# Expert gates of a two-layer model: from selection matmuls to a DMA through DRAM

### What is the reference?

```python
def _L0_ffn_ref(x, ...):                     # E = 4, TOPK = 2
    all_out = _experts_mlp(x, eW1, eb1, eW2, eb2, eW3, eb3)
    shared = _shared_mlp(x, sW1, sb1, sW2, sb2, sW3, sb3)
    gates = jax.nn.softmax(x @ gW + gb, axis=-1)
    topv, topi = jax.lax.top_k(gates, TOPK)
    topw = jax.nn.softmax(topv, axis=-1)
    sel = jnp.take_along_axis(all_out, topi[:, :, None, :], axis=-1)
    return shared + jnp.sum(sel * topw[:, :, None, :], axis=-1)

def _L1_ffn_ref(x, gate_w, gate_b, w1, b1, w2, b2, gamma, beta):   # E = 16, K = 2
    gate_logits = x @ gate_w + gate_b
    topk_vals, topk_idx = jax.lax.top_k(gate_logits, K)
    topk_w = jax.nn.softmax(topk_vals, axis=-1)
    h = jax.nn.relu(jnp.einsum('bsh,ehf->bsef', x, w1) + b1)
    expert_out = jnp.einsum('bsef,efh->bseh', h, w2) + b2
    sel = jnp.take_along_axis(expert_out, topk_idx[:, :, :, None], axis=2)
    moe = jnp.sum(topk_w[..., None] * sel, axis=2)
    y = x + moe
    ...                                       # layer norm of y

h = _L0_tok_ref(x, ...)                       # A: convolution and gate
h = h + _L0_attn_ref(_layernorm(h), ...)      # B: causal attention without softmax
h = h + _L0_ffn_ref(_layernorm(h), ...)       # C: 4 experts and a shared one
h = h + _L1_attn_ref(_layernorm(h), ...)      # D: attention in windows of 64
h = h + _L1_ffn_ref(_layernorm(h), ...)       # E: 16 experts
```

### What was edited?

The gates are no longer split in two parts. The turned gates (16 rows or 4 rows of 468) are stored by DMA into a DRAM tensor and read back, each row to 64 partitions, into w_all. The selection matmuls, the split on ACT and POOL, and ACT's eviction of E's pairs are gone. DVE adds the bias and multiplies in one operation from PSUM, and E's pairs take turns in banks 6 and 7. Room for w_all in SBUF comes from h_all, which becomes a ring of 8 groups. The issuing engine's list is now in ORDER too.

```diff
+RING = 8
-EXACT = {"sel_c": E0 * F, "sel_e": E1 * F, "query": 128, "rel": NH1 * WS}
+EXACT = {"query": 128, "rel": NH1 * WS}
...
     "act": (
...
-        "E.expert_out.0 D.flip.1 E.expert_in.2 E.expert_out.1 B.zed.2 E.expert_in.3 D.score.2 E.expert_out.2 "
+        "D.flip.1 E.expert_in.2 B.zed.2 E.expert_in.3 D.score.2 "
...
+    "sp": (
+        "E.spread.0 A.load.0 C.spread.0 E.store.0 "
+    ),
...
-        h_all = sb("h_all", [128, B * F])
+        h_all = sb("h_all", [128, max(RING * GF, NSPLIT + NEXACT)])
...
-        w_parts = {s: sb(f"w_parts{s}", [128, G * 2 * NE[s]], F32R) for s in NE}
-        w_feats = {s: sb(f"w_feats{s}", [128, N], F32R) for s in NE}
+        w_feats = {s: sb(f"w_feats{s}", [128, N]) for s in NE}
+        w_rows = {s: nc.dram_tensor(f"w_rows{s}", (NE[s], N), F32) for s in NE}
+        w_all = {s: sb(f"w_all{s}", [128, NE[s] // 2 * N]) for s in NE}
...
+            def spread(n, it, s, k):
+
+                sp.wait_ge(w_feats_made[s], n(s))
+                sp.dma_start(w_rows[s].ap(), w_feats[s][0:NE[s], :]).then_inc(w_kept[s], 16)
+                sp.wait_ge(w_kept[s], n(s, 16))
+                rows = w_rows[s].ap().rearrange("(j i) t -> i j t", i=2)
+                for i in range(2):
+                    sp.dma_start(w_all[s][64 * i:64 * i + 64, :].rearrange("f (j t) -> f j t", t=N),
+                                 rows[i].unsqueeze(0).to_broadcast([64, NE[s] // 2, N])).then_inc(w_spread[s], 16)
+
+            run(sp, "sp", {"load": load, "store": store, "spread": spread})
...
             def weights(n, it, s, k):                                  # pe
-                m = 2 * NE[s]
+                m = NE[s]
                 if s == C_:
                     pe.wait_ge(h1_made, n(C_, 4, 3))
-                pe.wait_ge(w_lo_made[s], n(s))
+                else:
+                    pe.wait_ge(e_weighted[0], n(E_, 4, 0))
+                pe.wait_ge(weight_made[s], n(s))
...
             def h2(n, it, s, p):                                       # pe
                 if p == 0:
                     pe.wait_ge(h1_made, n(C_, 4))
+                else:
                     pe.wait_ge(w_feats_made[C_], n(C_))
-                else:
-                    pe.wait_ge(relu2_made[0], n(C_))
                 for i in range(2):
-                    last = mm(bank[0][64 * i:64 * i + 64, 0:N], pl("w2c", (2 * p + i) * F, F),
+                    last = mm(bank[p][64 * i:64 * i + 64, 0:N], pl("w2c", (2 * p + i) * F, F),
                               hid1[:, (2 * p + i) * N:(2 * p + i + 1) * N], start=True, stop=True)
-                if p == 1:
-                    pe.wait_ge(h2_made[0], n(C_))
-                mm(bank[1][:, 0:N], ex("sel_c", p * 128, 128), w_feats[C_][:, :], start=True,
-                   stop=True).then_inc(h2_psum[p], 1)
+                last.then_inc(h2_psum[p], 1)
...
             def expert_out(n, it, s, j):                               # pe
                 if j == 0:
                     pe.wait_ge(w_feats_made[E_], n(E_))
+                elif j == 1:
+                    pe.wait_ge(e_weighted[1], n(E_, 4, 0))
                 else:
-                    pe.wait_ge(e_weighted[(j - 1) % 2], n(E_, 4, (j - 1) // 2 + 1))
-                mm(bank[6][:, 0:N], ex("sel_e", j * 128, 128), w_feats[E_][:, :], start=True, stop=True)
+                    pe.wait_ge(e_weighted[j % 2], n(E_, 4, j // 2))
                 for i in range(2):
                     e = 2 * j + i
                     pe.wait_ge(e_relu[e % 4], n(E_, 4, e // 4 + 1))
-                    last = mm(bank[7][64 * i:64 * i + 64, 0:N], pl("w2e", e * F, F), hid_e[e % 4][:, :],
+                    last = mm(bank[6 + j % 2][64 * i:64 * i + 64, 0:N], pl("w2e", e * F, F), hid_e[e % 4][:, :],
                               start=True, stop=True)
                 last.then_inc(e_out[j % 2], 1)
...
             def h2(n, it, s, p):                                       # dve
+                dve.wait_ge(w_spread[C_], n(C_, 32))
                 dve.wait_ge(relu2_made[p], n(C_))
-                v.tensor_tensor(hid2[:, p * N:(p + 1) * N], hid2[:, p * N:(p + 1) * N], bank[1][:, 0:N], ALU.mult).then_inc(h2_made[p], 1)
+                v.tensor_tensor(hid2[:, p * N:(p + 1) * N], hid2[:, p * N:(p + 1) * N],
+                                w_all[C_][:, p * N:(p + 1) * N], ALU.mult).then_inc(h2_made[p], 1)
...
             def expert_out(n, it, s, j):                               # dve
-                dve.wait_ge(e_taken[j % 2], n(E_, 4, j // 2 + 1))
-                v.tensor_tensor(pair_out[j % 4][:, :], pair_out[j % 4][:, :], bank[6][:, 0:N], ALU.mult)\
-                    .then_inc(e_weighted[j % 2], 1)
+                dve.wait_ge(e_added[j % 2], n(E_, 4, max(j // 2 - 1, 0)))
+                if j == 0:
+                    dve.wait_ge(w_spread[E_], n(E_, 32))
+                dve.wait_ge(e_out[j % 2], n(E_, 4, j // 2 + 1))
+                v.scalar_tensor_tensor(out=pair_out[j % 4][:, :], in0=bank[6 + j % 2][:, 0:N], scalar=pl("b2e", j, 1),
+                                       in1=w_all[E_][:, j * N:(j + 1) * N], op0=ALU.add, op1=ALU.mult).then_inc(e_weighted[j % 2], 1)
```

More of the change, by code:

```diff
@@ L101 @@
     ),
+    "sp": (
+        "E.spread.0 A.load.0 C.spread.0 E.store.0 "
+    ),
     "pool": (
-        "D.variance.0 E.variance.0 D.normalise.0 E.normalise.0 C.variance.0 D.window_k.0 E.weights.0 "
+        "D.variance.0 E.variance.0 D.normalise.0 E.normalise.0 C.variance.0 D.window_k.0 "
         "C.normalise.0 E.expert_out.0 E.expert_out.1 E.expert_out.2 E.expert_out.3 E.expert_out.4 E.expert_out.5 "
-        "E.expert_out.6 C.weights.0 E.expert_out.7 A.conv.0 E.variance2.0 A.variance.0 A.normalise.0 "
+        "E.expert_out.6 E.expert_out.7 A.conv.0 E.variance2.0 A.variance.0 A.normalise.0 "
     ),
@@ L315, in tower @@
         weight_made = {s: sem(f"weight_made{s}") for s in NE}
-        w_hi_made = {s: sem(f"w_hi_made{s}") for s in NE}
-        w_lo_made = {s: sem(f"w_lo_made{s}") for s in NE}
         w_psum = {s: sem(f"w_psum{s}") for s in NE}
         w_feats_made = {s: sem(f"w_feats_made{s}") for s in NE}
+        w_kept = {s: sem(f"w_kept{s}") for s in NE}
+        w_spread = {s: sem(f"w_spread{s}") for s in NE}
         prob_shifted = sem("prob_shifted")
@@ L344, in tower @@
         e_out = [sem(f"e_out{i}") for i in range(2)]
-        e_taken = [sem(f"e_taken{i}") for i in range(2)]
         e_weighted = [sem(f"e_weighted{i}") for i in range(2)]
@@ L352, in hg @@
         def hg(it, s):
-            return h_all[tok, bass.ds((it - s) * GF, GF)]
+            return h_all[tok, bass.ds((it - s) % RING * GF, GF)]
         def norm_of(s):
@@ L534, in weights @@
                 to = bank[1] if s == C_ else bank[6]
-                m = 2 * NE[s]
+                m = NE[s]
                 if s == C_:
                     pe.wait_ge(h1_made, n(C_, 4, 3))
-                pe.wait_ge(w_lo_made[s], n(s))
+                else:
+                    pe.wait_ge(e_weighted[0], n(E_, 4, 0))
+                pe.wait_ge(weight_made[s], n(s))
                 for b in range(G):
-                    last = nc.tensor.transpose(to[0:m, b * L:(b + 1) * L], w_parts[s][tok, b * m:(b + 1) * m].bitcast(F32),
-                                               ident[tok, 0:L])
+                    last = nc.tensor.transpose(to[0:m, b * L:(b + 1) * L], weight[s][tok, b * m:(b + 1) * m], ident[tok, 0:L])
                 last.then_inc(w_psum[s], 1)
@@ L563, in h2 @@
                     pe.wait_ge(h1_made, n(C_, 4))
+                else:
                     pe.wait_ge(w_feats_made[C_], n(C_))
-                else:
-                    pe.wait_ge(relu2_made[0], n(C_))
                 for i in range(2):
-                    last = mm(bank[0][64 * i:64 * i + 64, 0:N], pl("w2c", (2 * p + i) * F, F),
+                    last = mm(bank[p][64 * i:64 * i + 64, 0:N], pl("w2c", (2 * p + i) * F, F),
                               hid1[:, (2 * p + i) * N:(2 * p + i + 1) * N], start=True, stop=True)
-                if p == 1:
-                    pe.wait_ge(h2_made[0], n(C_))
-                mm(bank[1][:, 0:N], ex("sel_c", p * 128, 128), w_feats[C_][:, :], start=True,
-                   stop=True).then_inc(h2_psum[p], 1)
+                last.then_inc(h2_psum[p], 1)
             def h2_shared(n, it, s, k):
-                pe.wait_ge(relu2_made[1], n(C_))
+                pe.wait_ge(relu2_made[0], n(C_))
                 mm(bank[0][:, 0:N], pl("w2s"), hid1[:, E0 * N:(E0 + 1) * N], start=True,
@@ L585, in mlp_out @@
                         cols = slice(half_ * 2 * L, (half_ + 1) * 2 * L)
-                        v = hid2[:, i * N:(i + 1) * N][:, cols] if i < 3 else w_feats[C_][:, cols].bitcast(F32)
+                        v = hid2[:, i * N:(i + 1) * N][:, cols] if i < 3 else w_feats[C_][:, cols]
                         w = pl("w3c", i * F, F) if i < 3 else pl("eb3")
@@ L778, in weights @@
             def weights(n, it, s, k):
[L779 to L782, removed]
```

(15 more changed lines are left out.)

### Where does the old version spend its time?

How to read it: one execution, slowest core, us unless ns; L and a number is a source line. 1 busy time by engine, 2 the same in 40 slices (tenths; PEclk the granted TensorE clock), 3 DMA queues, 4 the chain that set the end, 5 groups by cost and what they waited for, 6 DMA issues and landing times. The chain is left out here.

```text
span 2549.3 us, 36911 instructions
## 1 busy us (share of the span) xinstructions
PE 2153.2 (84%) x11232; PEld 1200.2 (47%) x11232; DVE 1542.9 (61%) x3812; ACT 1344.6 (53%) x2724; POOL 752.3 (30%) x911
## 2 busy tenths in 40 slices
PE   4688888889888889888888988888988888898774
PEld 2344444545544545454554544454445455454342
DVE  2346666666666666666666666666666666666553
ACT  2245555555555555555555555555555555555443
POOL 1013233323323322333332232333233233223222
PEclk8789999999999999999999999999999999999887
DMA  2000000000000000000000000000000000000000
GB/s 80 9 5 1 7 6 6 6 1 5 6 6 6 6 6 0 6 6 6 6 6 4 2 6 6 6 6 6 0 6 6 6 6 6 6 0 3 3 3 4
DMA packets 32019, 17.04 MB, mean 7 GB/s; under 512 B 15600, under 2 KB 31600, under 8 KB 31728
## 3 DMA queue, kind: packets, MB, share of 16 engines
q1 hardware_dynamic: 31984, 16.61, 2.2%
HBM read 12.77 MB, written 3.83 MB: 7 GB/s over the span
## 5 line engine op out<-in xcount | busy, mean ns | idle before, releaser
L546 PE MATMUL bank<-feats,split_hi 128*128 128x468 f32 x736 | 319.4, 434 | 20.2 <-ACT hid L795 18.7
L850 ACT ACTIVATE hid_e<-bank,plain 128x468 f32<-128x468 f32 x512 | 305.3, 649 | 43.9 <-PE bank L547 42.9
L1126 POOL TENSOR_TENSOR parts<-normed,parts 117x256 fp32r<-117x256 f32 x128 | 98.3, 768 | 737.6 <-ACT parts L709 737.6
L1066 DVE TENSOR_TENSOR pair_out<-pair_out,bank 128x468 f32<-128x468 f32 x256 | 163.8, 640 | 242.9 <-ACT pair_out L859 242.7
L1159 POOL TENSOR_TENSOR moe<-moe,pair_out 128x468 f32<-128x468 f32 x192 | 227.9, 1187 | 197.4 <-DVE pair_out L1066 178.6
L547 PE MATMUL bank<-feats,split_lo 128*128 128x468 f32 x736 | 278.6, 378 | 0.0
L661 PE MATMUL bank<-hid_e,plain 128*64 128x468 f32 x1024 | 258.4, 583 | 0.0
L859 ACT ACTIVATE pair_out<-bank,plain 128x468 f32<-128x468 f32 x256 | 167.1, 653 | 158.5 <-PE bank L661 158.5
L497 PE MATMUL bank<-queries,keys 128*117 128x468 f32 x512 | 233.5, 579 | 6.3 <-ACT queries L743 2.9
L435 PE MATMUL bank<-plain,parts 117*128 117x117 f32 x512 | 103.5, 341 | 132.7 <-POOL parts L1126 132.1
L546 PEld LDWEIGHTS bank<-feats,split_hi 128*128 128x128 f32 x736 | 144.5, 196 | 150.4 <-issue 99.7
(11 more groups left out here) (163 smaller groups left out, 4324.4 us busy)
## 6 DMA issues: line engine op xcount, KB each, us to landing
x_in<-x_dram SPq DMA_DIRECT2D x32, 250.0 KB
out_dram<-y_out SPq DMA_DIRECT2D x32, 117.0 KB
h_all<-split_dram SPq DMA_DIRECT2D x1, 2048.0 KB, 7.7
plain<-plain_dram SPq DMA_DIRECT2D x1, 1466.5 KB, 10.8
h_all<-exact_dram SPq DMA_DIRECT2D x1, 960.0 KB, 12.8
```

The lines of the kernel that those rows point to most:

```text
L546: mm(to, hi(name, at, 128), v, start=True, stop=False)
L850: fn(hid_e[e % 4][:, :], bank[4 + e % 2][:, 0:N], ACT.Relu, bias=pl("b1e", e, 1)).then_inc(e_relu[e % 4], 1)
L1066: v.tensor_tensor(pair_out[j % 4][:, :], pair_out[j % 4][:, :], bank[6][:, 0:N], ALU.mult)\
```

### What were the times without the change?

| what | value |
|---|---|
| time, median of 3 | 2552.6 us (2551.68 to 2553.91) |
| the profiled execution: span | 2549.3 us |
| PE / DVE / ACT / POOL busy | 84% / 61% / 53% / 30% |
| mean granted TensorE clock | 0.935 |
| L657 matmul with sel_e, x256 | 119.6 us busy, 467 ns each |
| L572 matmul with sel_c, x64 | 482 ns each (median) |
| L661 matmul of second expert layer, x1024 | 258.4 us busy, 583 ns each |
| L859 ACT, eviction of a pair, x256 | 167.1 us busy, 653 ns each |
| L1066 DVE, weighting of a pair, x256 | 163.8 us busy, 640 ns each |
| DMA in all | 17.04 MB, mean 7 GB/s |

### What happened to the run time?

The kernel now needs 16.7% more time.

| kernel | time, median | ratio to before |
|---|---|---|
| before | 2553.3 us (4 runs) | |
| changed | 2979.0 us (4 runs, 2971.1 to 2986.3) | 1.167, 95% interval 1.1645 to 1.1692 |

The change makes the kernel 425.7 us slower, 13.3 us for each of 32 groups; forecast were 134 us in all, 4.2 us for each group. The profiled execution has a span of 2972.4 us; PE is busy 73% of it, DVE 52%, ACT 40%, and the mean granted TensorE clock is 0.850, against 0.935. One iteration takes 88.6 us, against 75.1.

What follows compares the result with a forecast made beforehand. The matmul engine (PE) was taken as the bound where E's experts run. Per iteration, -4.0 us of PE work + 5.8 (E's wait) + 2.4 (C's wait) = +4.2 us, 134 us over 32 groups: 2686 us, range 2540 to 2810.

Steps and rivals of the forecast that it cites:

- Where the change acts: Stretch of E's experts: PE is the bound and loses 4.0 us an iteration; ACT's shed 5.2 us gives nothing.
- Which wait ends last: DVE's first weighting of E waits for w_all, holding back the masking of omega; PE waits some 5.8 us.
- the size of E's trip: DMA before E's first weighting: store 2 us, 1.9 MB read near 7.7 us; landing 7.5 us late, +5.8 us an iteration.
- The term that was missing: The sum, -4.0 + 5.8 + 2.4 us an iteration, held no term for PE's clock behind a stall.
- C's trip: DMA before C's first weighting: 0.5 MB, gates at 1310.1, landing near 1315.6 us, 2.4 us late, +2.4 us an iteration.
- The other side: Both trips land within some 5 us of their gates, stalls shrink to about 2 us: about 2490 us; faster 0.21.

### Why was the prediction wrong?

**The main cause.** The kernel became 425.7 us slower because DVE, which works through its list in order, waits for the gates to come back from DRAM, and PE runs out of work behind it. With all transfers kept but the waits moved to where they never hold, and a constant in place of the gates, it took 2440.0 us, 113.6 us less than before the change. With C's round trip and its wait, and no transfer for E, it took 2589.8 us; with both it is 2979.0 us. So the change is the sum of -113.6 us (work removed; PE's busy time fell by 110.3 us), +149.8 us (C's wait) and +389.2 us (E's trip); divided by 32 groups, -3.6, +4.7 and +12.2 us. The forecast had -4.0, +2.4 and +5.8 in their places.

**Where the change acts.** The prediction said that PE is the bound in the stretch of E's experts and that 4.0 us of its work an iteration go, while what ACT sheds gives nothing more. Right: 3.6 us were gained when no wait stood in the way. That DVE's operation keeps its length was not so (702 ns against 640), but it cost little or nothing.

**Which wait ends last.** It said that DVE's first weighting of E stands still until the gates land, and holds back the masked omega that PE needs. Right: in the trace PE is idle for 10.04 us and DVE's masking ends it. When four steps of DVE's list were put ahead of the weighting, with nothing else changed, the time fell from 2979.0 to 2809.8 us. The rest of E's cost stayed, 220 us: PE then stopped a few steps later, for a weighted pair that frees a bank, and its clock fell again.

**The step that failed: the size of E's trip.** The prediction took 7.7 us for the 1.9 MB, from a setup transfer of 2 MB, and 2 us for the small store, and forecast a stall of 5.8 us. The stall was 10.0 us. The store took 1.5 us, but DVE could start only 11.7 us after the read was issued, 13.3 us after the gates were ready and not 9.9: 3.4 us of the difference. PE also came to the stop 0.8 us sooner after the gates were ready than before the change (5.2 us, against 6.0), because part of the work taken from it lay ahead of the stop; that part only lengthened the wait.

The setup wrote all 128 partitions in one transfer; the change writes partitions 0 to 63 in one transfer and 64 to 127 in a second. Their rate is 210 GB/s at a full DMA share, where the setup reached 413. Reading stretches of 14976 bytes in place of 1872 gave 3007.6 us, and bytes that no two partitions share (weights in place of the gates) gave 3016.3 us with long stretches and 2990.1 us with short ones, so neither pieces nor sharing is the reason. The same long, unshared bytes in one transfer over 128 partitions gave 412 GB/s and 2842.6 us, DVE's wait for E falling from 12.8 us an iteration (409.1 in all) to 8.7 (276.8). That is still 157 us above the forecast of 2686 us, and only about 29 of them go to the longer store of that form (3007.6 against 2979.0 us): a read at the pace that the prediction took for granted would not have made it right. The rest of the error is in the next two terms.

The Trainium skill, "SBUF — State Buffer", section "Door 1: The DMA port swizzle (why `[64,N]` ≈ `[32,N]`)", says that partitions 0 to 63 reach eight of the sixteen ports that DMA writes through, and 64 to 127 the other eight, and gives 196 GB/s for the first 64 partitions and 328 for 128, at 1 MiB. Its section "Can I just issue two DMAs to hit both halves?" says that two such transfers go one after the other. The trace agrees in the pace, with 210 GB/s for the halves and 412 for the whole; the ports themselves show in no trace here.

**The term that was missing: PE's clock.** The sum had nothing for what a stall does to the matmuls behind it. PE was idle from 1477.05 us; the granted clock averages 0.69 of full speed from 1480 to 1484 and 0.50, the 1.2 GHz level, from 1484 to 1488. Three groups of matmuls behind the stall took 1.82, 2.08 and 1.42 us, where they took 1.01, 1.13 and 0.79. They overlap; by their starts, the stretch from the first of them to the next matmuls of the keys took 5.2 us in place of 3.0, so 2.2 us an iteration are lost. The stall of 10.0 us and these 2.2 make the 12.2 us that E's trip costs by the runs. Of the 6.4 us by which this term was too small, 3.4 are the later landing, 0.8 PE's earlier stop and 2.2 the clock. Over the execution the mean clock fell from 0.935 to 0.850.

**C's trip.** The prediction landed C's gates 5.5 us after they were ready and priced the wait at 2.4 us. The 5.5 us do not follow from its own two figures: 2 us for the store, and 7.7 us for 2048 KB, which is 1.8 us for 468 KB, make 3.8 us and a wait of 0.6. That 5.5 came near the measured 5.9 us (1518.43 to 1524.30 in one iteration) is luck. DVE waited 3.2 us in the mean, PE then waits 3.0 us for the convolution's folded output (96.2 us in all), and the trip costs 4.7. PE's matmuls behind that wait are long, as behind E's: in that iteration the granted clock is 0.50 from 1530 to 1536 us, and the last layer of the mixture (L591, 16 matmuls) takes 3.4 us from start to end, where it took 1.8. With these 1.6 us the 3.0 come to 4.6. So beside a small error in the wait, the term was too small by the same omission.

**The other side.** The prediction gave a faster kernel if both trips landed within some 5 us. C's came near (5.9 us), E's did not: even with one read over 128 partitions DVE's weighting began 7.5 us after the read was issued, and the store stands ahead of that, 1.5 us in the changed kernel.

### What carries over to other kernels?

Before taking work off the bounding engine in exchange for a round trip through memory, find what stands behind the waiting operation in its engine's list. The wait costs all of that, and the clock with it: here the stall of 10.0 us for E cost another 2.2 us by the slow clock behind it. Price a transfer from one that spans the same partitions: in this kernel 64 partitions took 210 GB/s and 128 took 412. Moving independent steps ahead of the waiting one was worth 169 us here, without another byte moved; 220 us of the wait's cost stayed, because PE then stopped for a free bank. Work that is saved ahead of such a stop gives nothing: it only lets the engine arrive at the wait sooner.

### What did the runs show of the hardware that was not expected?

- Two transfers of 64 partitions each moved 210 GB/s at a DMA share of 1.05 (1475 to 1484 us), 247 at most in a 2 us stretch of the run with unshared bytes, at 1.12; one of 128 partitions moved 412 GB/s with a share of 0.97. A full DMA share did not mean the full rate.
- No cost shows of 64 partitions reading the same 15 KB of DRAM, just written (3007.6 us shared, 3016.3 us not shared), nor of pieces of 1872 bytes against 14976 (2979.0 us against 3007.6; the longer stretches needed a store that took 0.5 us more).
- A transfer of 1.9 MB at 209 GB/s beside PE, DVE and ACT at work did not slow PE, which was busy 5.00 of 5.00 us at the full clock; its omega matmuls took 1.01 us for four there, as before the change.
- At the end of 10.0 us of idle time PE's granted clock stood at 0.50, and in the stretch from 1488 to 1492 us, with PE busy for all of it, it still averaged 0.53.
